# A decoder kernel on eight cores: ScalarE's function tables loaded by hand, output weights scaled on GpSimd, two more steps with split projections

**Profile.** One profiled execution on the slowest core, in us unless ns is written; L12 is line 12 of the kernel. 1 busy time (PEld: TensorE's weight loads), 2 busy tenths in 40 slices (PEclk: granted clock), 3 DMA queues, 4 the chain that ended last, 5 costly groups with the idle time before them and its releaser, 6 DMA issues.

```text
span 404.8 us, 6767 instructions; the slowest of 8 cores (401.6 to 404.8 us)
## 1 busy us (share of the span) xinstructions
PE 351.7 (87%) x2292; PEld 271.5 (67%) x2292; DVE 264.9 (65%) x671; ACT 274.4 (68%) x600; POOL 178.8 (44%) x159
## 2 busy tenths in 40 slices
PE   6948778899799658899998999879999789999993
PEld 5633323288677436787887887769787579977772
DVE  1589989978555628997777968655367784424212
ACT  2797975455075357868889889787547689984222
POOL 0069999919500047874648468562205330000000
PEclk9977989999755659999999999989999999999997
DMA  6499900008920034753555624532009740000000
GB/s 159 150 204 239 321 12 1 0 4 222 317 108 2 2 70 145 141 145 76 151 124 133 171 37 146 98 112 80 2 0 314 223 108 2 0 2 0 2 0 14
DMA packets 32535, 40.84 MB, mean 101 GB/s; under 512 B 20348, under 2 KB 22556, under 8 KB 31389
## 3 DMA queue, kind: packets, MB, share of 16 engines
q1 hardware_dynamic: 32501, 40.41, 37.7%
HBM read 38.09 MB, written 0.21 MB: 95 GB/s over the span
## 4 chain that ended last, share of the span: by engine, by line
PE 31%; DVE 13%; ACT 13%; issue 5%; POOL 1%; DVEq 0%; ACTq 0%; POOLq 0%
PE psum L1667 4%; PE psum L2550 4%; DVE s_acc L2007 3%; PE psum L1749 3%; PE psum L2240 3%; PE psum L2568 2%; PE psum L187 2%; PE psum L189 2%; PE psum L188 2%; PE psum L2193 2%; ACT L1838 2%; PE psum L2230 1%; DVE s_seg L2042 1%; PE psum L1737 1%; ACT L1843 1%
## 5 line engine op out<-in xcount | busy, mean ns | idle before, releaser
L459 POOL TENSOR_TENSOR m_drive<-m_dtu,m_b_all 128x1024 f32<-128x1024 f32 x15 | 36.0, 2413 | 22.3 <-DVE m_dtu L742 22.3
L2007 DVE SCALAR_TENSOR_TENSOR s_acc<-psum,s_conv,s_acc 128x255 f32<-128x255 f32 (+2 forms) x96 | 38.8, 473 | 9.2 <-ACT s_acc L1821 9.2
L757 DVE TENSOR_TENSOR_SCAN m_state<-psum,m_drive 128x1024 f32<-128x1024 f32 x16 | 36.3, 2282 | 2.5 <-POOL m_drive L459 1.5
L607 PE MATMUL psum<-m_read,ident 128*128 128x512 f32 x52 | 28.1, 668 | 8.6 <-DVE m_read L769 8.5
L1749 PE MATMUL psum<-s_ring_out,s_yg 128*128 128x256 f32 x128 | 32.0, 395 | 1.3 <-DVE s_yg L2052 1.3
L679 ACT ACTIVATE psum<-m_dt,m_a 128x255 f32<-128x255 f32 x64 | 26.6, 461 | 8.7 <-DVE m_state L757 8.7
L237 ACT ACT_TABLE_LOAD x21 | 26.9, 1283 | 1.2 <-PEq L2760 0.8
L1749 PEld LDWEIGHTS psum<-s_ring_out,s_yg 128*128 128x128 f32 x128 | 24.1, 196 | 4.9 <-ACT s_ring_out L1871 1.2
L1960 POOL TENSOR_TENSOR s_sq_sum<-s_sq_sum,s_sq 128x512 f32<-128x512 f32 x15 | 19.2, 1278 | 16.7 <-ACT s_sq L1877 16.5
L607 PEld LDWEIGHTS psum<-m_read,ident 128*128 128x128 f32 x52 | 9.9, 208 | 22.8 <-DVE m_read L769 13.9
L1667 PE MATMUL psum<-x_feat,s_ring_in 128*128 128x256 f32 x96 | 22.8, 383 | 0.0
(11 more groups left out here) (396 smaller groups left out, 1080.7 us busy)
## 6 DMA issues: line engine op xcount, KB each, us to landing
s_ring_in<-in_s_w_in SPq DMA_DIRECT2D x32, 256.0 KB, 5.2
x_w_gu<-in_x_w_gu SPq DMA_DIRECT2D x1, 4224.0 KB
s_ring_out<-in_s_w_out SPq DMA_DIRECT2D x16, 256.0 KB, 5.8
x_w_dn<-in_x_w_dn SPq DMA_DIRECT2D x1, 2112.0 KB
f_d_w<-in_f_d_w SPq DMA_DIRECT2D x2, 1024.0 KB, 11.7
m_b_all<-m_bc_dram SPq DMA_DIRECT2D x4, 512.0 KB, 8.1
s_w_bc<-in_s_w_bc SPq DMA_DIRECT2D x1, 2048.0 KB, 11.1
a_w_q<-in_a_w_q SPq DMA_DIRECT2D x1, 2048.0 KB, 17.1
```

The source lines that it names most:

```text
L459: return eng.tensor_tensor(drive[:, n % SLOTS, :, :], dtu[:, :, :], b_all[:, n, :].unsqueeze(1).broadcast_to([P, MC, TOK]), ALU.mult)
L607: mm = pe.matmul(psum[:, Y + h, :], sh.ident[:, :], src.rearrange("p m n -> p (m n)"), start=False, stop=n == MS - 1, skip_group_check=True)
L757: v.tensor_tensor_scan(flat(state, n % SLOTS), decay, flat(drive, n % SLOTS), 0.0, ALU.mult, ALU.add).then_inc(scan_done, 1)
L2007: ins = v.scalar_tensor_tensor(out=dst[:, f, back:SEQ], in0=bank(b)[:, f, 0:SEQ - back], scalar=k.conv[:, row, SK - 1 - back:SK - back], i ...
```

**Starting point.**

- median of 3 runs (lowest to highest): 407.17 us (406.21 to 408.43)
- the profiled execution: 406.49 us, span 404.8 us on its slowest core
- busy, share of the span: PE 87%, ACT 68%, PEld 67%, DVE 65%, POOL 44%
- granted TensorE clock, mean of a core: 0.914 to 0.928

**Reference program.**

```python
x = layernorm(x + mamba(x))        # 512 channels, 16 states, softplus(dt)
x = layernorm(x + token_experts(x))
x = layernorm(x + thought_ffn(x))  # four gelu steps on one vector, sigmoid gate
x = layernorm(x + ssd(x))
x = layernorm(x + cross_attention(x))
x = layernorm(x + moe(x))

def mamba(x):
    u, z = split(x @ W_in); u = silu(conv3(u) + conv_b)
    dt_in, B, C = split(u @ W_x)                       # 128, 16, 16 columns
    dt = softplus(dt_in @ W_dt + b_dt)
    h[t] = exp(dt * -exp(A_log)) * h[t-1] + dt * u * B # for each of 16 states
    return ((h * C).sum(states) + D * u) * silu(z) @ W_out

def ssd(x):                                            # 64 heads of 64, 8 groups, chunks of 32 tokens
    gate, h_BC, dt = split(x @ in_proj_w.T)            # 4096, 6144, 64 columns
    hidden, B, C = split(silu(conv4(h_BC) + conv_b))
    dt2 = softplus(dt + dt_bias)
    A_cum = cumsum(-exp(A_log) * dt2)                  # inside a chunk
    y = chunk_products(hidden, B, C, A_cum, dt2) + D * hidden
    yg = y * silu(gate)
    return norm_w * yg * rsqrt(mean(yg * yg) + eps) @ out_proj_w.T
```

**Modification.** Table sets are loaded by an instruction written into the program; before, `bring_in` ran a one-element activation, and the load came with it. Exp and Ln are taken from one set, number 6. In the Mamba stage the copy of B and C goes from ScalarE to VectorE, the softplus is finished half by half, and the first piece of B's broadcast holds one state in place of four. In the SSD's opening -exp(A_log) moves into the stage before, |v| is taken from PSUM, the low part of x is made by VectorE, and the transposes of the sums are issued between the two first B and C projections. The output weights w_out are scaled by norm_w on GpSimd, not on ScalarE. WHOLE_STEPS goes from 6 to 4.

```diff
@@ -127,6 +127,7 @@
 ROOT = ACT.Abs_reciprocal_sqrt
+TABLE_OF = {ACT.Exp: 6, ACT.Ln: 6, ACT.Silu: 18, ACT.Gelu: 10, ACT.Sigmoid: 2, ROOT: 15}

@@ -225,7 +226,6 @@
         self.rs_tmp = sb("rs_tmp", [P, 2, 16])
-        self.looked_at, self.looks = sb("looked_at", [P, 48]), 0
         self.eps = sb("eps", [P, 2])
@@ -234,8 +234,7 @@

-        act.activation(self.looked_at[:, self.looks:self.looks + 1], self.ones[:, 0:1], function)
-        self.looks = self.looks + 1
+        act.add_instruction(mybir.InstLoadActFuncSet(name=self.nc.get_next_instruction_name(), act_func_set_id=TABLE_OF[function]))

@@ -340,8 +339,10 @@

-    def scalar(self, act):
+    def scalar(self, act, then=None):
         self.root(act, slice(0, self.x.n), self.x.n)
+        if then:
+            self.sh.bring_in(act, then)
         for t in range(self.x.n):
@@ -370,7 +371,7 @@
 SM_COLS = dict(conv_w=MC * 3, conv_b=MC, b_dt=MC, a_log=MC * MS, d=MC)
-PIECE = 4
+PIECES = (0, 1, 4, 8, 12, 16)
 FAR = (4, 7, 10)
@@ -410,7 +411,7 @@
             "dt_mm", "dt_positive", "abs_made", "log_done", "dt_ready", "dtu_ready"))
-        b_loaded = [s(f"m_b_loaded{i}") for i in range(MS // PIECE)]
+        b_loaded = [s(f"m_b_loaded{i}") for i in range(len(PIECES) - 1)]
         decay_ready, drive_ready, scan_done, read_ready, summed = (s("m_" + n) for n in (
@@ -455,8 +456,9 @@

-        def drive_by(eng, n):
-            return eng.tensor_tensor(drive[:, n % SLOTS, :, :], dtu[:, :, :], b_all[:, n, :].unsqueeze(1).broadcast_to([P, MC, TOK]),
+        def drive_by(eng, n, part=slice(0, MC)):
+            shape = [P, part.stop - part.start, TOK]
+            return eng.tensor_tensor(drive[:, n % SLOTS, part, :], dtu[:, part, :], b_all[:, n, :].unsqueeze(1).broadcast_to(shape),
                                      ALU.mult)
@@ -479,9 +481,8 @@
             sp.wait_ge(bc_stored, 16)
-            for i in range(MS // PIECE):
-                n = i * PIECE
-                sp.dma_start(b_all[:, n:n + PIECE, :], bc_dram[n:n + PIECE, :].partition_broadcast(P)).then_inc(b_loaded[i], 16)
+            for i, (n, end) in enumerate(zip(PIECES, PIECES[1:])):
+                sp.dma_start(b_all[:, n:end, :], bc_dram[n:end, :].partition_broadcast(P)).then_inc(b_loaded[i], 16)
             for j, n in enumerate(FAR):
@@ -523,7 +524,7 @@
             for n in range(1, MS):
-                pool.wait_ge(b_loaded[n // PIECE], 16)
+                pool.wait_ge(b_loaded[sum(n >= end for end in PIECES[1:])], 16)
                 if n >= SLOTS:
@@ -633,7 +634,6 @@
         def _(act):
-            act.wait_ge(const_made, 1)
             sh.bring_in(act, ACT.Silu)
@@ -647,9 +647,8 @@
             flat_a = neg_a[:, :, :].rearrange("p a b -> p (a b)")
+            sh.bring_in(act, ACT.Exp)
             act.activation(flat_a, small[:, col["a_log"]], ACT.Exp).then_inc(a_ready, 1)
-            act.wait_ge(bc_mm, 1)
-            act.activation(bc[:, :], psum[0:2 * MS, BC, 0:TOK], ACT.Copy).then_inc(bc_ready, 1)
             act.wait_ge(a_ready, 1)
@@ -659,13 +658,10 @@
                 act.activation(soft[:, part, :], soft[:, part, :], ACT.Exp, scale=-1.0).then_inc(ln_ready, 1)
-            for h, part in enumerate(HALVES):
                 act.wait_ge(ln_ready, h + 1)
                 act.activation(soft[:, part, :], soft[:, part, :], ACT.Ln, bias=1.0).then_inc(log_done, 1)
-            sh.bring_in(act, ACT.Exp)
             act.wait_ge(resets_made, 1)
             act.wait_ge(a_ready, 2)
-            act.wait_ge(dt_ready, len(HALVES))
             def make_second(q):
@@ -676,6 +672,8 @@
                 for m in range(MC):
+                    if n == 0 and m % (MC // 2) == 0:
+                        act.wait_ge(dt_ready, m // (MC // 2) + 1)
                     a = act.activation(half_bank(decay_bank(n), m)[:, 1:TOK], dt[:, m, 1:TOK], ACT.Exp, scale=neg_a[:, m, n:n + 1])
@@ -696,6 +694,7 @@
             act.wait_ge(z_kept, 2)
+            sh.bring_in(act, ACT.Silu)
             for part in HALVES:
@@ -723,6 +722,8 @@
             v.tensor_copy(dt_in[:, :], psum[:, DT_IN, 0:TOK]).then_inc(dt_in_ready, 1)
+            v.wait_ge(bc_mm, 1)
+            v.tensor_copy(bc[:, :], psum[0:2 * MS, BC, 0:TOK]).then_inc(bc_ready, 1)
             v.wait_ge(const_made, 3)
@@ -737,12 +738,12 @@
                 v.tensor_tensor(dt[:, part, :], dt[:, part, :], soft[:, part, :], ALU.add).then_inc(dt_ready, 1)
-            for h, part in enumerate(HALVES):
                 v.wait_ge(dt_ready, h + 1)
                 v.tensor_tensor(dtu[:, part, :], dt[:, part, :], u[:, part, :], ALU.mult).then_inc(dtu_ready, 1)
-            v.wait_ge(dtu_ready, len(HALVES))
-            v.wait_ge(b_loaded[0], 16)
-            link(drive_by(v, 0))
+                v.wait_ge(dtu_ready, h + 1)
+                v.wait_ge(b_loaded[0], 16)
+                link.mark(drive_by(v, 0, part))
+            link.wait()
             flat = lambda tile, slot: tile[:, slot, :, :].rearrange("p m n -> p (m n)")
@@ -989,6 +990,7 @@
     w.first = first
+    w.neg_a = w.plain("s_neg_a", [SH, 1])
     w.w_bc = w.tile("s_w_bc", [P, NB, KC, P])
@@ -1218,7 +1221,8 @@
             "summed", "means_mm", "up_mm", "down_mm", "gate_mm", "bc_mm"))
-        half_made, rooted, out_var, out_rooted = (s("f_" + n) for n in ("half_made", "step_rooted", "out_var", "out_rooted"))
+        half_made, rooted, out_var, out_rooted, neg_a_made = (s("f_" + n) for n in (
+            "half_made", "step_rooted", "out_var", "out_rooted", "neg_a_made"))
         minus_half, step = sh.tmp(2)
@@ -1307,12 +1311,17 @@
                     sh.bring_in(act, ROOT)
+            sh.bring_in(act, ACT.Sigmoid)
             act.wait_ge(gate_mm, NT)
             act.activation(gate[:, :, :].rearrange("p t n -> p (t n)"), psum[:, GATE, :], ACT.Sigmoid).then_inc(gate_ready, 1)
+            sh.ssd.wait(act)
+            sh.bring_in(act, ACT.Exp)
+            act.activation(sh.ssd.neg_a[:, :], sh.ssd.head[:, 1:2], ACT.Exp).then_inc(neg_a_made, 1)
             norm.prepare(act)
...
             act.activation(sh.rstd[:, :], sh.mean_var[:, :, 1], ROOT, bias=sh.eps[:, 1:2]).then_inc(out_rooted, 1)
-            norm.scalar(act)
+            norm.scalar(act, then=ACT.Exp)
+            act.wait_ge(neg_a_made, 1)

@@ -1472,7 +1481,7 @@
 RING_IN, RING_OUT = 2, 3
-WHOLE_STEPS = 6
+WHOLE_STEPS = 4

@@ -1527,7 +1536,6 @@
         acum, to_last, dt = (sb("s_" + n, [P, NT, SH]) for n in ("acum", "to_last", "dt"))
-        neg_a = sb("s_neg_a", [SH, 1])
         dt_f, a_f, cum_f, last_f = (sb("s_" + n, [SH, TOK]) for n in ("dt_f", "a_f", "cum_f", "last_f"))
@@ -1545,8 +1553,8 @@
         cum_stored, cum_loaded = s("s_cum_stored"), [s(f"s_cum_loaded{q}") for q in range(2)]
-        dt_mm, dt_biased, log_done, last_ready, cum_ready, dt_ready, turned, copied = (s("s_" + n) for n in (
-            "dt_mm", "dt_biased", "log_done", "last_ready", "cum_ready", "dt_ready", "turned", "copied"))
+        dt_mm, abs_made, dt_positive, log_done, last_ready, cum_ready, dt_ready, turned, copied = (s("s_" + n) for n in (
+            "dt_mm", "abs_made", "dt_positive", "log_done", "last_ready", "cum_ready", "dt_ready", "turned", "copied"))
         bc_mm, bc_tap0, bc_conv, bc_done, score_mm, score_read = (s("s_" + n) for n in (
@@ -1682,7 +1690,7 @@
                 if r == BATCH_ROUNDS:
-                    pe.wait_ge(dt_biased, 1)
+                    pe.wait_ge(dt_positive, 1)
                 elif r > BATCH_ROUNDS:
@@ -1771,12 +1779,9 @@
             def step(i, exists):
-                if i == 0:
-                    turn_sums()
                 if not is_early(i):
...
                 if i == 0:
-                    spread_sums(0)
                     group_scores(0)
@@ -1804,8 +1809,10 @@
             mm.then_inc(dt_mm, 1)
-            for r in range(BATCH_ROUNDS):
-                project_bc(r)
+            project_bc(0)
+            turn_sums()
+            project_bc(1)
+            spread_sums(0)
             pipeline(NPAIR, step, 2)
@@ -1865,11 +1872,6 @@
                         make_w_hi(i + 1, 0)
-                    q = (i - 1) % RING_OUT
-                    act.wait_ge(out_loaded[q], 16 * ((i - 1) // RING_OUT) + 16)
-                    for f in range(2):
-                        act.activation(w_out[:, q, f, :], w_out[:, q, f, :], ACT.Copy,
-                                       scale=k.norm_w[:, 2 * (i - 1) + f:2 * (i - 1) + f + 1]).then_inc(w_scaled, 1)
                 if exists(2):
@@ -1889,15 +1891,15 @@
                 for r in at(i, STEPS):
+                    sh.bring_in(act, ACT.Exp)
                     exponentials(r)
+                    sh.bring_in(act, ACT.Silu)

...
             act.activation(whole(x.hi), whole(x.feat), ACT.Copy).then_inc(x_hi_made, 1)
-            link(act.activation(neg_a[:, :], k.head[:, 1:2], ACT.Exp))
             act.wait_ge(dt_mm, 1)
-            act.activation(dt_f[:, :], psum[0:SH, BC, 0:TOK], ACT.Identity, bias=k.head[:, 0:1]).then_inc(dt_biased, 1)
```

(38 more changed lines are left out.)

**After the run.** New time over old: 1.0256, so slower.

The changed kernel takes 417.83 us (median of 4 runs, 417.1 to 423.34) against 407.26 us: ratio 1.0256, 95% interval 1.0218 to 1.0295. The forecast was 399.6 us, between 395.5 and 403.5 us.

A forecast was written before the change was run, and what follows sets the result against it. Bounds assumed: two softplus chains waiting on ScalarE's table loads, and SSD steps limited by ScalarE and TensorE. Gains of 1.5 + 2.2 + 0.8 + 2.8 + 0.3 = 7.6 us gave 399.6 us, between 395.5 and 403.5 us.

The forecast's parts named there:

- GpSimd takes the scaling over at an estimated 2.6 us a pair: SSD split pairs: two half-width pieces a step add 2.6 us to GpSimd's 10.87 us a pair, fitting into 15.7 us.
- the right way to a slower kernel: SSD pairs: 1.28 us scaling pieces delay GpSimd's later work; pairs about 18.5 us, 8.4 us lost, 410.8 us; chance of slower 0.03.
- other gains that it counted: Outside the ScalarE scaling gain: Mamba softplus 1.5 us, SSD opening 2.2 us, earlier split 0.8 us, stage-end look-ups 0.3 us.
- Taking 0.91 us a step off ScalarE: SSD split pairs: moving w_out's scaling off ScalarE, whose chain sets the pace, gives 2.8 us over about four pairs.
- TensorE's 15.2 us, the bound that was named: SSD split pairs: without scaling on ScalarE, TensorE's 15.21 us busy time bounds the pair, so at most 1.2 us is gained.
- The 0.7 us a pair that were counted: SSD split pairs: gain expected per pair from taking scaling off ScalarE, with waits left, for about four pairs.
- Splitting the projections from the fifth step on: SSD's fifth and sixth step: TensorE-bound at 16.40 us, against 15.21 us for a split pair; 0.8 us of 1.2 gained.
- The Mamba softplus: Mamba stage: two 1.28 us table loads ahead of the first exponentials go and halves overlap better; 1.5 us of 2.6 gained.
- The SSD's opening: SSD's start: the 1.28 us Ln load and a pass of about 0.5 us go, transposes come earlier; 2.2 us gained.
- the product for dt bounded the opening's start: SSD's opening: dt's product ends at 148.96 us in any case, so removing the load for Exp is worth little.
- The 0.3 us for fewer small look-ups at the stage ends: Stage ends: fewer small look-ups give 0.3 us.

**Why the prediction was wrong.**

**The main cause: scaling the output weights on GpSimd made GpSimd the limit of the SSD's steps.** Moving that scaling alone, in the kernel before, took it from 407.9 us (the runs beside it) to 414.4 us; putting it alone back on ScalarE took the changed kernel from 417.8 to 409.4 us. A pair of steps, 16.4 us before, became 17.6 us, with GpSimd busy for 16.3 us of it, and up to about 20 us where TensorE's clock fell as well. What stands behind the scaling in GpSimd's program came late, above all the low part of w_x (the second of the two parts into which the projection weights are split): TensorE waited 2.54 us for it in the pair of 17.6 us, and 0.3 us at the most in the same pairs before. By marks in the timelines (the Silu of a step, median of the cores) the eight steps from the sixth to the fourteenth took 73.7 us in place of 65.2 us.

**The step that failed** was that GpSimd takes the scaling over at an estimated 2.6 us a pair, which fits into pairs of 15.7 us. Both halves of it failed: the price, and that a low price is free. The prediction took each of a step's two pieces as half as long as a 1.28 us piece of twice the width. The four of a pair took 5.7 us in the pair of 17.6 us. The least a piece took was 0.91 us and the most 2.47 us, the mean 1.27 us (all 32 on the slowest core), and they were long where VectorE's work with two inputs from SBUF ran beside them. From the timeline of the changed kernel, two pieces of one step with what VectorE ran in the middle of them, and last the two pieces of an earlier step:

```profile
231.50 3.32 POOL L1963 TENSOR_SCALAR s_ring_out<-s_ring_out,s_norm_w 128x256 f32<-128x256 f32 x2
232.00 1.06 DVE L2050 TENSOR_TENSOR s_seg<-s_cum_rows,s_minus 128x512 f32<-128x512 f32 x1
232.95 1.12 DVE L2051 TENSOR_TENSOR s_seg<-s_cum_rows,s_to_last 128x512 f32<-128x512 f32 x1
...
178.82 1.81 POOL L1963 TENSOR_SCALAR s_ring_out<-s_ring_out,s_norm_w 128x256 f32<-128x256 f32 x2
```

The first two took 3.32 us. The two that began at 178.82 us, beside which VectorE ran only the last 0.4 us of a convolution, took 1.81 us. The Trainium skill, GPSIMD Engine Reference, section "8. Key points", states that GpSimd shares its SBUF interfaces with VectorE and is in contention with VectorE instructions that have two SBUF inputs, as the two VectorE rows shown have; the 3.32 against 1.81 us agree.

With one wide two-input piece of 1.04 us in place of the two, the kernel took 412.4 us. So 5.4 us of the loss went with the form of the scaling. But at 2.1 us a pair, less than the 2.6 us of the forecast, a pair still took 17.1 us, where it took 16.2 us with the scaling left out. The rows show where about that much went: the wide piece puts GpSimd's sum of squares 1.0 us later, VectorE's low part of w_z then runs beside it and takes 1.57 us once a pair, and with the scaling left out it begins as the sum ends and takes 0.69 us. That these 0.88 us are the 0.9 us of the pair was not tried apart.

The prediction named the right way to a slower kernel: pieces of 1.28 us each that hold up the low parts and chunk matrices. It worked it out nearly as it came, with GpSimd at 16.0 us a pair (16.31 measured), pairs of 18.5 us (18.4 on average) and 8.4 us lost in four pairs (8.5), and gave it a chance of 0.03. Its 410.8 us for that case lie 7.0 us under the measured time; 4.8 us of that are other gains that it counted, of which next to nothing came. The step to mend there was the weighing: a new kind of instruction on a shared engine, priced by a row of another kind.

**TensorE's clock added to it.** The forecast had no term for this. Where GpSimd came late by most, TensorE sat idle for 3.28 us, and its granted clock in the records then went to the lower level, 1.2 GHz, for 3.4 us (0.50 from 213.6 to 217.0 us). Windows of the changed kernel, with length, then the busy time of TensorE, its weight loads, VectorE, ScalarE and GpSimd, then the granted clock, the DMA share and GB/s: the wait, then two stretches behind it:

```profile
208.80:212.40 3.60, 0.36 (x7) 0.12 (x3) 2.69 (x6) 1.63 (x3) 3.52 (x4) 1.00 0.14 25
212.40:215.00 2.60, 2.56 (x14) 2.47 (x15) 2.38 (x3) 0.55 (x2) 2.60 (x2) 0.72 0.61 84
215.00:217.60 2.60, 2.60 (x10) 2.06 (x9) 2.10 (x6) 0.56 (x3) 1.88 (x2) 0.62 0.95 233
```

Eight projection products behind it took 3.26 us where they take 1.89 us elsewhere, and the two steps took 19.96 us in place of 17.58 us. Between the sixth and the fourteenth step such a stretch came two or three times on each core of the changed kernel, and on no core of the kernel before, of that with the scaling back on ScalarE or of that with one wide scaling piece. An estimate of its weight, with the late pieces that lead to it: 73.7 us are 3.4 us more than four pairs of 17.6 us, of the 8.5 us lost.

**Taking 0.91 us a step off ScalarE was to give 2.8 us.** With no scaling at all, four pairs gained 0.4 us together (64.7 against 65.2 us). TensorE's 15.2 us, the bound that was named, was not the next limit: the pair is a chain that goes from ScalarE's Silu and weight part over VectorE's low part, segments and convolution, back to ScalarE, through the exponentials and both table loads, to ScalarE's tap (the first product of the convolution, read from PSUM) and VectorE's convolution. ScalarE's timeline of the kernel without scaling; the idle times at the Silu show the waits on VectorE:

```profile
231.48 0.63 ACT L1884 ACTIVATE s_acc<-s_acc 128x512 f32<-128x512 f32 x1 [0.78 <-DVE s_acc L2006]
...
232.50 0.62 ACT L1859 ACTIVATE s_w_z<-s_ring_in 128x512 fp32r<-128x512 f32 x1
233.13 1.28 ACT L237 ACT_TABLE_LOAD   x1
234.43 1.06 ACT L1850 ACTIVATE s_seg<-s_seg 128x1024 f32<-128x1024 f32 x1
235.51 1.28 ACT L237 ACT_TABLE_LOAD   x1
236.80 1.02 ACT L1828 ACTIVATE s_acc<-psum,s_conv 128x256 f32<-128x256 f32 x2
...
240.32 0.63 ACT L1884 ACTIVATE s_acc<-s_acc 128x512 f32<-128x512 f32 x1 [0.45 <-DVE s_acc L2006]
```

The second load, for Silu, now stands ahead of the tap; before it stood behind it. VectorE waits 2.87 us for that tap here and waited 0.72 us before; its rows, without scaling and before:

```profile
237.85 2.43 DVE L2006 SCALAR_TENSOR_TENSOR s_acc<-psum,s_conv,s_acc 128x255 f32<-128x255 f32 x6 [2.87 <-ACT s_acc L1828]
```

```profile
217.08 2.43 DVE L2007 SCALAR_TENSOR_TENSOR s_acc<-psum,s_conv,s_acc 128x255 f32<-128x255 f32 x6 [0.72 <-ACT s_acc L1821]
```

The 0.7 us a pair that were counted were there once. In the kernel before with the scaling alone moved, where the load for Silu still stands behind the tap, the first pair of split steps took 15.7 us on all eight cores in place of 16.4 us, ahead of the pairs in which GpSimd came late:

```profile
203.11:218.82 15.71, 15.05 (x120) 13.24 (x120) 12.64 (x29) 13.41 (x23) 14.48 (x12) 1.00 0.58 148
```

VectorE waited 1.44 us for the tap there. So the new place of the load is a likely reason for the missing half microsecond a pair in the kernel without scaling; moving the load back was not tried, and the cause stays open.

**Splitting the projections from the fifth step on was to give 0.8 us.** It cost time. With the rest of the change in, steps 4 to 6 take 15.5 or 15.6 us with whole products and 17.0 us with split ones (scaling on ScalarE in the latter); before they took 16.4 us. From the fourth step to the fourteenth, with the scaling on ScalarE, it is 81.3 us with whole products against 82.4 us with split ones. A split product must wait for GpSimd's low part, which stands behind the three pieces of the chunk matrices; TensorE waited 1.16 us for it at the fifth step, and whole products don't. Beside the scaling on GpSimd the kernel lost 5.2 us by the earlier split (it took 412.6 us with the split from the seventh step on again), of which 2.9 us fell in the steps behind; why it reaches so far was not isolated (the stretches at the lower clock were two or three on a core there, against one or two with the later split).

**The Mamba softplus was to give 1.5 us and gave nothing.** The two loads behind the first exponentials did go. But VectorE's program now waits for the load of B between the two halves of the softplus. VectorE's timeline of the changed kernel:

```profile
20.30 0.69 DVE L742 TENSOR_TENSOR m_dtu<-m_dt,m_u 128x512 f32<-128x512 f32 x1
22.46 0.69 DVE L461 TENSOR_TENSOR m_drive<-m_dtu,m_b_all 128x512 f32<-128x512 f32 x1 [1.47 <-DMA m_b_all<-m_bc_dram]
23.07 0.68 DVE L740 TENSOR_TENSOR m_dt<-m_dt,m_soft 128x512 f32<-128x512 f32 x1
...
25.24 2.29 DVE L758 TENSOR_TENSOR_SCAN m_state<-psum,m_drive 128x1024 f32<-128x1024 f32 x1
```

ScalarE had both halves of Ln at 20.32 us, and the first scan still began at 25.24 us, against 25.20 us before. The Trainium skill, ScalarE: Activation LUTs, section "Table sets: the hidden batching unit", names a set that holds both exp and ln, so that one load serves both; the trace agrees: in the Mamba softplus Exp ends at 17.61 us and Ln starts at 17.64 us, and no load stands between the two functions in either softplus.

**The SSD's opening was to give 2.2 us and gave about nothing over its first four steps.** From the SSD's start to the Silu of step 4 the kernels took 41.4 us before, 42.3 us changed, 41.4 us with the scaling back and 41.6 us with scaling and split back (medians of the cores). The first step came 0.2 to 1.1 us earlier in these three and the next three steps lost it. In the changed kernel it came 19.1 to 19.6 us behind the start on four cores, and 20.5 us on the other four, where TensorE's granted clock was at the lower level for 3.4 us in the opening; before it came at 20.2 us on all. In the new order the first projection of x stands behind other products; the DMA queue's next weight load waits for it, and behind that load stand the stores of the sums and then the chunk matrices. The stores start 1.0 us later, and the loads behind them wait 3.85 us for them to land, against 2.32 us before; why they land later was not isolated. Issues of the queue, before and changed:

```profile
158.57 1.45 SPq L1643 DMA_DIRECT2D s_cum_dram<-s_acum  x3
162.34 3.61 SPq L1620 DMA_DIRECT2D s_cum_rows<-s_cum_dram  x8
166.54 2.71 SPq L1632 DMA_DIRECT2D s_mat<-s_comp  x4
```

```profile
159.58 1.47 SPq L1651 DMA_DIRECT2D s_cum_dram<-s_acum  x3
164.90 3.63 SPq L1628 DMA_DIRECT2D s_cum_rows<-s_cum_dram  x8
168.65 2.74 SPq L1640 DMA_DIRECT2D s_mat<-s_comp  x4
```

The first chunk matrices were computed 0.6 us earlier than before (165.91 against 166.51 us) and sent 2.1 us later, and TensorE waited 2.97 us for them on the slowest core. There its granted clock was 0.50 from 176.0 to 179.4 us, right behind that wait, and the fourth step's Silu came at 45.0 us in place of 41.4 us.

**What held:** the table loads between Exp and Ln went, the product for dt bounded the opening's start (the first activation behind it began at 149.06 us), and ScalarE's time per pair fell, by 1.6 us of the 1.8. None of these was on the path for its full length. The 0.3 us for fewer small look-ups at the stage ends came: behind the SSD the kernels with them gone take 113.2 or 113.3 us, the two with them 113.5 or 113.6 us.

**What to carry to other kernels.**

Before work moves to an engine that looks half idle, count its busy time in the stage concerned (here 10.9 of 16.4 us) and price the work by rows of the same instruction at the same neighbours, not by width from another one; where there are no such rows, give the dear case a real chance. Then ask what stands behind the new work in that engine's order (here the low part that TensorE waits for) and what it is pushed beside on another engine. When a chain passes back and forth between two engines, taking work off one of them is worth only what lay on the chain. A run with the work left out shows that, if nothing else of the change stands in the same chain: here a pair gained 0.2 us of 1.8 us with a table load in a new place, and 0.7 us once with the load in the old one.

**What the runs showed of the hardware that was not expected.**

- GpSimd's multiplication by a factor per partition, 128x256, took 0.91 to 2.47 us a piece, 1.8 to 3.4 us for a step's two; one two-input multiplication of 128x512 with a broadcast factor took 1.04 us in the median at the same place of the program (1.03 to 1.71 us). In a quiet spell of VectorE two instructions of half the width cost 1.7 times the single one (1.81 against 1.04 us).
- VectorE's low part of w_z, 128x512 with two inputs from SBUF, took 1.57 us beside GpSimd's sum of squares and 0.69 us when it began as that sum ended.
- A 3.28 us wait of TensorE was followed by granted clocks of 0.72 and 0.62 in the next two windows of 2.6 us, so a late engine was paid for twice. Behind the 2.54 us wait of the next pair the clock stayed at 1.00.
